# Slot lists by one-hot products instead of scatters; weight casts and projection steps spread over attention

## The edit

The two lists in DRAM, their fills and the 32 scatters go. In their place VectorE builds, in group 7, a one-hot matrix of every token's row in its block and of its block, TensorE multiplies them (32 small matmuls), and VectorE takes the lists from the sums. The casts of W1 and Wo2 are issued one at a time, one for every seven units, two of sixteen Wo2 pieces in each group; the output projection's weights come in four pieces. The plan of projection steps is filled at an even rate, with one unit of rest after each pair of banks.

```diff
-    plan = [[] for _ in range(128)]
-    at = 0
+    runs = []
     for i in range(0, len(seq), 2):
         two = tuple(seq[i:i + 2])
         kind = two[0][0]
         for part in range(n_parts(kind)):
-            n = n_steps(kind)
             for phase in range(2):
-                for u in range(0, n, 2):
-                    plan[at] = [(two, part, phase, v) for v in range(u, min(u + 2, n))]
-                    at += 1
-
-        at += 1 if kind in ("NQ", "NK") else 2
-    assert at <= 128
-    return plan
+                runs += [(two, part, phase, u) for u in range(n_steps(kind))]
+
+        runs.append(None)
+
+    def spread(rate):
+        plan, at, credit = [[] for _ in range(128)], 0, 0.0
+        for n in range(124):
+            credit = min(credit + rate, 3.0)
+            if at < len(runs) and runs[at] is None:
+                at += 1
+                continue
+            while at < len(runs) and runs[at] and credit >= 1 and len(plan[n]) < 2:
+                if plan[n] and plan[n][-1][:3] != runs[at][:3]:
+                    break
+                plan[n].append(runs[at])
+                at += 1
+                credit -= 1
+        return plan, at >= len(runs) - 1
+
+    rate = 1.0
+    while not spread(rate)[1]:
+        rate += 0.01
+    return spread(rate)[0]
...
-        def sp_ffn_lists(sy, p):
-            lo = p * NSLOT
-            with nc.allow_non_contiguous_dma(reason="slot lists"):
-                sy.dma_start(out=idxg[:, :], in_=perm_g[bass.ds(lo, NSLOT), :].rearrange(
-                    "(b p) o -> p (b o)", p=128)).then_inc(f_ix, 16)
...
             sy.wait_ge(s_F, n_groups)
             sy.dma_start(out=bos[:, :], in_=bo_h[:, :]).then_inc(s_bos, 16)
-            sy.wait_ge(s_wo2c, 16 * 8)
-            for c in range(8):
-                sy.dma_start(out=wo2[:, c * 4096:(c + 1) * 4096], in_=wo2bf[c]).then_inc(s_wo2, 16)
+            sy.wait_ge(s_wo2c, 16 * 16)
+            for c in range(16):
+                sy.dma_start(out=wo2[:, c * 2048:(c + 1) * 2048], in_=wo2bf[c]).then_inc(s_wo2, 16)
 
             sy.wait_ge(s_O, 32)
+            sy.wait_ge(f_ix, 1)
...
-            done = 0
             for g in range(NP):
                 if g + 2 < NP:
 
                     ge.wait_ge(s_F, pos_last[g] + 1)
                     load_w(g + 2)
-                for c in range(16):
-                    if c % 4 == 0:
-                        ge.wait_ge(s_P, 128 * g + 8 * c + 1)
-                    cast_w1(done)
-                    done += 1
-                if g == 1:
-                    ge.wait_ge(s_dst, 1)
-                    ge.wait_ge(s_fl, 32)
-                    for tt in range(16):
-                        for table in (perm_g, perm_s):
-                            ge.indirect_dma_start(
-                                out=table, out_offset=bass.IndirectOffsetOnAxis(desti[:, tt:tt + 1], 0),
-                                in_=tokid[:, tt:tt + 1], in_offset=None).then_inc(s_prm, 16)
-                if g == 3:
-                    for c in range(8):
-                        ge.dma_start(out=wo2bf[c], in_=wo2_h[c]).then_inc(s_wo2c, 16)
-                if g == 2:
-                    ge.wait_ge(s_xbs[0], 16 * 8)
-                    ge.wait_ge(s_xbs[1], 16 * 8)
-                    ge.wait_ge(s_rt, 16)
-                    ge.dma_start(out=wo[:, :], in_=wo_h[:, :]).then_inc(s_wo, 16)
-
+                for c in range(18):
+
+                    ge.wait_ge(s_P, 128 * g + 7 * c + 1)
+                    if c % 9 == 8:
+                        ge.dma_start(out=wo2bf[2 * g + c // 9], in_=wo2_h[2 * g + c // 9]).then_inc(s_wo2c, 16)
+                    else:
+                        cast_w1(16 * g + c - c // 9)
+                    if g == 2 and c % 4 == 3:
+                        if c == 3:
+                            ge.wait_ge(s_xbs[0], 16 * 8)
+                            ge.wait_ge(s_xbs[1], 16 * 8)
+                            ge.wait_ge(s_rt, 16)
+                        lo = 2048 * (c // 4)
+                        ge.dma_start(out=wo[:, lo:lo + 2048], in_=wo_h[:, lo:lo + 2048]).then_inc(s_wo, 16)
...
+            def lists(k):
+
+                if k == 0:
+                    te.wait_ge(s_li, 1)
+                    te.wait_ge(s_E, n_ve)
+                for tt in range(4 * k, 4 * k + 4):
+                    for h in range(2):
+                        ins = te.matmul(fb[h][:, 0:54], oneR[h * 64:h * 64 + 64, tt * 128:(tt + 1) * 128],
+                                        oneB[h * 64:h * 64 + 64, tt * 54:(tt + 1) * 54],
+                                        start=(tt == 0), stop=(tt == 15))
+                if k == 3:
+                    ins.then_inc(s_lp, 1)
...
+                if g == NP - 1 and 40 <= r < 48:
+                    lists((r - 40) // 2)
...
+        def ve_onehot(ve, link, R, B):
+
+            for tt in range(16):
+                ve.tensor_scalar(out=R[:, tt * 128:(tt + 1) * 128], in0=iota, scalar1=srow[:, tt:tt + 1],
+                                 scalar2=None, op0=ALU.is_equal)
+            b4 = B[:, :].rearrange("p (t k b) -> p t k b", k=3, b=NBLK)
+            link(ve.tensor_tensor(out=b4[:, :, 0, :], in0=sblk[:, :].unsqueeze(2).to_broadcast([128, 16, NBLK]),
+                                  in1=iota[:, 0:NBLK].unsqueeze(1).to_broadcast([128, 16, NBLK]),
+                                  op=ALU.is_equal))
+            ve.tensor_scalar(out=b4[:, :, 1, :], in0=b4[:, :, 0, :], scalar1=rowid, scalar2=None, op0=ALU.mult)
+            return ve.tensor_tensor(out=b4[:, :, 2, :], in0=b4[:, :, 0, :],
+                                    in1=iota[:, 0:16].unsqueeze(2).to_broadcast([128, 16, NBLK]), op=ALU.mult)
+
+        def ve_lists(ve, link, total, tok, out):
+
+            link(ve.scalar_tensor_tensor(out=tok[:, :], in0=total[:, 36:54], scalar=128.0, in1=total[:, 18:36],
+                                         op0=ALU.mult, op1=ALU.add))
+            link(ve.scalar_tensor_tensor(out=out[:, :], in0=total[:, 0:18], scalar=-float(T), in1=tok[:, :],
+                                         op0=ALU.mult, op1=ALU.add))
+            link(ve.tensor_scalar(out=idxs[:, :], in0=out[:, :], scalar1=float(T), scalar2=None, op0=ALU.add))
+            ve.tensor_copy(out=idxg[:, :], in_=tok[:, :]).then_inc(f_ix, 1)
...
-                ve.tensor_copy(out=desti[:, :], in_=dsel[:, :]).then_inc(s_dst, 1)
+
+                link(ve.tensor_scalar(out=lm[:, :], in0=dsel[:, :], scalar1=1.0 / 128,
+                                      scalar2=0.5 / 256 + 0.5, op0=ALU.mult, op1=ALU.add))
+                link(ve.tensor_scalar(out=sblk[:, :], in0=lm[:, :], scalar1=8388608.0, scalar2=None,
+                                      op0=ALU.add))
+                link(ve.tensor_scalar(out=sblk[:, :], in0=sblk[:, :], scalar1=8388609.0, scalar2=None,
+                                      op0=ALU.subtract))
+                link(ve.scalar_tensor_tensor(out=srow[:, :], in0=sblk[:, :], scalar=-128.0, in1=dsel[:, :],
+                                             op0=ALU.mult, op1=ALU.add))
+                ve.sem_inc(s_dst, 1)
...
+                if g == NP - 1 and r == 22:
+                    ve.wait_ge(s_io, 16)
+                    ve_onehot(ve, link, oneR, oneB).then_inc(s_li, 1)
+                if g == NP - 1 and r == 56:
+                    ve.wait_ge(s_lp, 1)
+                    link(ve.tensor_copy(out=lsum[:, :], in_=fb[0][:, 0:54]))
+                    link(ve.tensor_tensor(out=lsum[:, :], in0=lsum[:, :], in1=fb[1][:, 0:54], op=ALU.add))
+                    ve_lists(ve, link, lsum, ltok, lout)
```

More of the change, by code:

```diff
@@ L108, in build @@
     w1_h = nc.dram_tensor("w1_c", [NE * 16, 128, 2048], F32, kind="ExternalInput").ap()
-    wo2_h = nc.dram_tensor("wo2_c", [8, 128, 4096], F32, kind="ExternalInput").ap()
+    wo2_h = nc.dram_tensor("wo2_c", [16, 128, 2048], F32, kind="ExternalInput").ap()
     bo_h = nc.dram_tensor("bo_b", [128, D], F32, kind="ExternalInput").ap()
@@ L119, in build @@
     w1bf = nc.dram_tensor("w1bf", [NE * 16, 128, 2048], BF16, kind="Internal").ap()
[L120 to L124, removed]
+    wo2bf = nc.dram_tensor("wo2bf", [16, 128, 2048], BF16, kind="Internal").ap()
+    cf = np.zeros((128, 145), dtype=np.float32)
     cf[:, 0:128] = np.eye(128)
@@ L127, in build @@
     cf[:, 136:144] = CAP * np.arange(8) - 1.0
+    cf[:, 144] = np.arange(128)
+    iota_c = nc.inline_tensor(np.ascontiguousarray(np.broadcast_to(np.arange(128, dtype=np.float32), (128, 128))),
+                              name="iota_c").ap()
     cf_c = nc.inline_tensor(cf, name="cf_c").ap()
@@ L134, in build @@
     cb_c = nc.inline_tensor(cb, name="cb_c").ap()
-    tok_c = nc.inline_tensor((np.arange(16)[None, :] * 128 + np.arange(128)[:, None])
-                             .astype(np.int32), name="tok_c").ap()
     ctx = ExitStack()
@@ L143, in sb @@
             return stack.enter_context(nc.sbuf_tensor(name, [128, cols], dt))
-        constf = sb(ctx, "constf", 144, F32)
```

(114 more changed lines are left out.)

## The computation

```python
xn  = layernorm(x)                          # x: 4 x 4096 x 1024
att = layernorm(relu(mha(xn) @ Wo + bo))    # 16 heads of 64, softmax, all 4096 keys
expert = argmax(xn @ Wr.T)                  # one of 8 experts for a token
inter  = gelu(xn @ W1[expert] + b1[expert]) # 1024 -> 4096
ffn = layernorm(inter @ Wo2 + bo2 + xn) * gamma + beta
out = x + att + ffn
```

## Where the time went without the edit

| | |
|---|---|
| time, median of 3 runs | 2018.76 us (1974.92, 2018.76, 2174.73) |
| the profiled execution: its time | 1975.09 us |
| its span, slowest core | 1973.5 us (cores 1935.5 to 1973.5) |
| mean granted TensorE clock of the cores | 0.960 to 0.971 |
| TensorE matmuls busy | 1715.9 us (87%) |
| ScalarE busy | 1362.4 us (69%) |
| VectorE busy | 724.1 us (37%) |
| exponentials (L1064) | 1024, 1128 ns each; 130.5 us of idle time before them |
| waits of TensorE put down to "issue" | 52.9 us at the value matmuls, 44.7 us at the scores |
| copy of a V bank (L1166) | 687 ns |
| chain that ended last | PE 74%, issue 9%, DVE 7%, ACT 7% |
| DMA rate in the span's slices of 49 us | 3 to 292 GB/s, mostly 196 to 235 in the FFN |

### Its profile

How to read it: one execution, slowest core, us unless ns; L and a number is a source line. 1 busy time by engine, 2 the same in 40 slices (tenths; PEclk the granted TensorE clock), 3 DMA queues, 4 the chain that set the end, 5 groups by cost and what they waited for, 6 DMA issues and landing times.

```text
span 1973.5 us, 42947 instructions; the slowest of 8 cores (1935.5 to 1973.5 us)
## 1 busy us (share of the span) xinstructions
PE 1715.9 (87%) x15720; PEld 978.0 (50%) x15720; DVE 724.1 (37%) x1304; ACT 1362.4 (69%) x1540; POOL 348.9 (18%) x382
## 2 busy tenths in 40 slices
PE   4888998844998997979999998878879999999995
PEld 4664454422455454445445454333356666666652
DVE  4652444422344343225244344224701212342223
ACT  4767999843999997979999999996653332233220
POOL 1110001041100001000000000000140443444335
PEclk9889999976999998989999999999989999999998
DMA  8974534463336428994342425722485776566642
GB/s 215 241 184 60 85 47 70 76 43 3 71 76 103 87 44 97 109 124 75 60 87 45 86 45 130 182 54 86 160 292 168 235 227 209 196 209 227 196 143 102
DMA packets 58078, 244.06 MB, mean 124 GB/s; under 512 B 13680, under 2 KB 14064, under 8 KB 54416
## 3 DMA queue, kind: packets, MB, share of 16 engines
q0 software_dynamic: 25584, 138.07, 37.1%
q1 hardware_dynamic: 31712, 102.79, 16.7%
q10 hardware_dynamic: 576, 0.36, 0.1%
HBM read 295.55 MB, written 106.07 MB: 204 GB/s over the span
## 4 chain that ended last, share of the span: by engine, by line
PE 74%; issue 9%; DVE 7%; ACT 7%; DMA 2%; another core or an unknown queue 1%; DVEq 0%; ACTq 0%; POOL 0%; POOLq 0%; SPq 0%
PE acc L870 20%; PE sc L859 13%; PE zp L671 13%; PE yp L684 12%; PE fb L771 7%; PE fb L776 5%; ACT P L1064 4%; DVE stA L1297 1%; DVE stB L1298 1%; PE fb L786 1%; ACT rt L1075 1%; DMA xt<-xseq 1%; PE fb L736 1%; DMA tokid<-tok_c 1%; DVE rt L1371 1%
## 5 line engine op out<-in xcount | busy, mean ns | idle before, releaser
L1064 ACT ACTIVATE P<-sc,negm 128x1024 bf16<-128x1024 f32 x1024 | 1070.3, 1128 | 130.5 <-PE sc L859 70.2
L870 PE MATMUL acc<-P,V 64*128 64x512 bf16 x4096 | 637.4, 381 | 84.6 <-issue 52.9
L859 PE MATMUL sc<-QT,KT 64*128 64x512 bf16 x2048 | 411.5, 383 | 82.3 <-issue 44.7
L870 PEld LDWEIGHTS acc<-P,V 64*128 64x128 bf16 x4096 | 224.4, 94 | 205.4 <-issue 123.7
L671 PE MATMUL zp<-xeT,w1r 128*128 128x288 bf16 x2048 | 291.7, 288 | 13.7 <-ACT xeT L965 7.4
L976 ACT ACTIVATE hT<-zp,small 128x288 bf16<-128x288 f32 (+2 forms) x256 | 120.1, 469 | 244.3 <-PE zp L671 233.5
L859 PEld LDWEIGHTS sc<-QT,KT 64*128 64x128 bf16 x2048 | 124.5, 94 | 322.6 <-issue 290.0
L684 PE MATMUL yp<-wo,hT 128*128 128x512 bf16 x1088 | 271.5, 379 | 0.0
L671 PEld LDWEIGHTS zp<-xeT,w1r 128*128 128x128 bf16 x2048 | 200.8, 98 | 109.1 <-issue 16.1
L589 POOL DMA_DIRECT2D w1bf<-w_c x128 | 61.9, 492 | 921.4 <-ACT P L1064 836.4
L771 PE MATMUL fb<-xnT,wqkv 64*128 64x512 bf16 x1344 | 209.3, 379 | 0.0
(11 more groups left out here) (137 smaller groups left out, 1278.2 us busy)
## 6 DMA issues: line engine op xcount, KB each, us to landing
w1bf<-w_c POOLq DMA_DIRECT2D x128, 512.0 KB
w1r<-w1bf SPq DMA_DIRECT2D x128, 512.0 KB
xt<-xseq SPq DMA_DIRECT2D x32, 512.0 KB, 6.6
xb_scr<-xnf POOLq DMA_DIRECT2D x16, 512.0 KB, 8.5
wo2bf<-wo_c POOLq DMA_DIRECT2D x8, 1024.0 KB, 62.2
wo<-wo2bf SPq DMA_DIRECT2D x8, 1024.0 KB, 27.8
res_scr<-rt SPq DMA_DIRECT2D x16, 512.0 KB
xn_scr<-xnf POOLq DMA_DIRECT2D x16, 256.0 KB, 7.1
```

Of the source, the lines that this page charges most:

```text
L859: ins = te.matmul(sc[n % 2][:, h * 512:(h + 1) * 512], KT[g % 2][h * 64:(h + 1) * 64, c * 128:(c + 1) * 128], QT[g % 2][h * 64:(h + 1) * 6 ...
L870: return te.matmul(acc[h][:, :], V[(n // 128) % 2][lo:lo + 64, c * 192 + h * 64:c * 192 + h * 64 + 128], P[n % 6][lo:lo + 64, h * 512:(h + ...
L1064: se.activation(out=P[n % 6][:, :], in_=sc[n % 2][:, :], func=AF.Exp, bias=negm[g % 2][:, :], scale=0.125).then_inc(s_P, 1)
```

## Forecast, written ahead of the run

ScalarE's exponentials were taken as the clock through attention, TensorE just below. Terms of -56, -20, -5, +5 and +8 us sum to minus 68 us from 1975, about 1907 us, range 1875 to 1950.

## Measured

The kernel after takes 1879.88 us (median; 1876.95 to 1904.07), the kernel before 1999.05 us with the run made beside it (1974.92 to 2174.73). The ratio is 0.95, with a 95% interval of 0.9473 to 0.9527. The medians include executions in which the cores of a die ran slower, and the ratio leaves these out (1974.92 and 1979.34 us are left of before), so the comparison to make is some 1977 against 1879 us. In the profiled executions the slowest core's span went from 1973.5 us to 1877.9 us, 95.6 us less; all eight cores lie between 1866.0 and 1877.9 us.

What follows compares the result with a forecast made beforehand.

Steps and rivals of the forecast that it cites:

- The burst of casts: Attention, 765 to 920 us: eight 1 MB casts of the second weight matrix go; 27 us lost, 20 taken back.
- the costs: Three added: one-hot products in the last group, nothing; shorter rest after bank pairs, plus 5 us; late reload, plus 8 us.
- The scatters: Attention, 410 to 480 us: removing 32 indirect scatters ends ScalarE stops of 45.32 and 11.97 us; minus 56 us.
- The even plan of projection steps: Other attention groups: evener projection steps and casts should trim small losses, minus 5 us.
- the shorter rest after a pair of banks: Attention: rest shrinks from two units to one, while two bank copies of 0.69 us must end in it; plus 5 us.
- The one-hot lists: Last attention group: the one-hot products sit where there are no projections, so they cost nothing.
- The late reload of Wo2: Output projection: 8.4 MB reload moves there ahead of residual stores, 19 MB in all, 65 to 95 us; plus 8 us.
- The slower case of the forecast: Bank waits stall TensorE 0.5 us in all 113 pairs, late reload holds the FFN 40 us: about 2011 us.

## Looking back

### Why the prediction was right, and which of its terms were mis-sized

The forecast was 1907 us, 68 us less than 1975; the kernel took 1879.88 us. The direction and the two places where time was to be won hold up in the traces; the gain was undersized by some 27 us. Two terms were mis-sized. The burst of casts was put at 20 us and the groups that held it lost 35 us of length; the costs were put at 13 us, and no more than 5 us can be found, whose cause is another than the forecast's. The main cause of the gain is that idle time of ScalarE in attention is gone: 130.5 us stood ahead of the exponentials before, 41.3 us after. Two places of the old kernel held most of it, the stretch with the 32 scatters in group 1 (group g is the g-th pair of heads, 128 exponentials) and the stretch with the burst of eight 1 MB casts in groups 3 and 4. That is what the traces show; that each of the two edits alone would bring its part was not tried, since no run changed one without the other.

**The scatters (forecast 56 us off).** Group 1 went from 203.9 to 143.7 us on the slowest cores, 60.2 us, and from 187.1 to 144.2 us in the mean of the eight cores. The forecast had ScalarE stop after the scatters are issued; the trace has the stop begin with the first of them, in the last quarter of group 1. The timeline of the kernel before, core 7, shows GpSimd's first and last scatter and TensorE's waits. TensorE stopped at 418.2 us, 2 us after the first scatter was issued, and its next matmul came when the last was issued:

```profile
416.15 1.05 POOL L607 DMA_INDIRECT perm_g<-tokid,desti  x1 [0.35 <-issue]
...
454.52 0.96 POOL L607 DMA_INDIRECT perm_s<-tokid,desti  x1 [0.27 <-issue]
...
455.36 1.04 PE L870 MATMUL acc<-P,V 64*128 64x512 bf16 x4 [37.13 <-issue]
...
464.34 0.61 PE L859 MATMUL sc<-QT,KT 64*128 64x512 bf16 x2 [5.81 <-issue]
```

Is this a lack of DMA bandwidth? From 418 to 455 us the core's DMA engines were busy all the time (share 1.00) at only 43 GB/s. In the last part it isn't that. ScalarE's second stop ran from 464.1 to 476.1 us, and the DMA view of 458 to 475 us has nothing in it:

```profile
DMA  0000000000000000000000000000000000000000
...
DMA packets 0, 0.00 MB, mean 0 GB/s; under 512 B 0, under 2 KB 0, under 8 KB 0
```

So the compute engines waited from 465 to 475.7 us while this core's DMA engines moved nothing that the trace shows. They went on together, when the lists were read back, which waits for all 32 scatters:

```profile
475.72 0.38 SPq L423 DMA_DIRECT2D idxg<-perm_g  x1
475.99 1.29 DVE L1166 CAST V<-fb 128x512 bf16<-128x512 f32 x2 [57.78 <-remote]
```

The landing of the core's own scatters can't be all of it: on core 1 the lists were read back at 460.8 us, and ScalarE still stopped from 473.1 to 484.8 us. The forecast took the hole as one thing that goes with the scatters, and it went. The strongest rival is that the burst of four W1 casts just ahead of the scatters, or the old plan of projection steps, made it. Groups 5 and 6 of the kernel before are the control: they have the same fours and the same kind of plan and no scatters, and took 137.1 and 139.3 us on the same core; in group 5, seven of the eight cores took 137.0 to 137.6 us and one 143.3 us. That speaks for the scatters, but it is an argument between groups, not an experiment. What of the scatters stops the core, their issue by GpSimd, their 4-byte writes, or what other cores do meanwhile, stays open. The Trainium skill (DMA: Bandwidth & Descriptors, Specifications) states that below 512 B an SDMA engine does read-modify-write; no run here shows whether that matters.

**The burst of casts (forecast 20 us off).** This is the term that failed most in size: groups 3 and 4 got shorter by 35.4 us on the slowest cores, and by 33 us in the mean of the eight. The forecast took one window, 765 to 920 us, saw 27 us lost there and took back 20. The 7 us it kept back had no ground in a row, and the window missed what lay ahead of it. The burst was issued from 749.5 us on, inside group 3, where ScalarE idled 2.5 us in the 100 units ahead of it and 17.3 us in the 28 behind it. So group 3 (from 643 us) loses nearly as much as group 4 (from 797.5 us): both had 154 us, and the undisturbed length was to be had from group 5, 137.1 us. Read so, the trace of before would have said 34 us (154.5 + 154.1 - 2 x 137.1). Nor was anything left behind: both groups now take what group 5 takes.

The mechanism can be read from the traces more closely than the forecast did. TensorE's long waits in the burst have no semaphore behind them:

```profile
762.08 1.03 PE L870 MATMUL acc<-P,V 64*128 64x512 bf16 x4 [5.09 <-issue]
...
776.03 0.39 PE L859 MATMUL sc<-QT,KT 64*128 64x512 bf16 x2 [4.06 <-issue]
...
790.40 1.03 PE L870 MATMUL acc<-P,V 64*128 64x512 bf16 x4 [4.07 <-issue]
```

The profile of the kernel before has a DMA queue of kind "instruction", q8: 141 packets and 2.31 MB, 16 KB each. Its packets set beside those waits, worked out from the trace:

```
q8 packet of 16 KB, from - to us     TensorE resumes
759.72 - 760.93                      762.08
773.79 - 775.06                      776.03
787.93 - 789.34                      790.40
```

Over the eight cores of the kernel before, attention has 72 waits of TensorE above 1.5 us that end in "issue", 302 us in all. Of these, 64 end 0.8 to 1.6 us after such a packet has landed, although one comes only every 12 us; the other eight all lie in the scatters' stretch. Groups 3 and 4 hold 46 of the 72, 22 us a core. In the kernel after, three are left on eight cores, 8 us in all. All three end 1.3 to 1.5 us after a packet, and they lie in group 2, where a piece of the projection's weights is now cast right behind a piece of W1. The reading that fits is that TensorE waited for its own instructions, whose packet comes late when casts stand in the DMA engines; the profile doesn't say whose instructions a packet holds, and no run took the burst alone away. The cast packets of 32 KB took 4.7 us each in the burst (median; half of them 4.5 to 4.9), against 2.4 us in group 5, and the waits shown are 4.1 to 5.1 us. By the Trainium skill (DMA: Bandwidth & Descriptors, Queues, rings and completion order) a DMA engine goes round the queues that have work, a packet at a time. If so, a refill would wait about one packet, and the two sizes should be near each other, as they are here.

The waits are not the whole loss. In groups 3 and 4 of core 7 the long ones sum to 23.1 us. The rest goes with the clock: for some 4 us behind a stop it is down (0.50 from 762 to 766 us, the 1.2 GHz level), a set of four value matmuls takes 1.03 to 1.08 us there where 0.61 us is usual, and TensorE is busy 12.7 us longer in the two groups than after the change. Together that is 36 us, for 35.4 us lost.

**The even plan of projection steps (forecast 5 us off, and 5 us on for the shorter rest after a pair of banks).** Both were guesses, and both are about nothing in the time. Where neither a burst nor the scatters act, in group 5, a group went from 137.1 to 136.4 us, and that includes casts one by one for casts in fours. TensorE's waits for copies of the banks do come to some 5 us over the attention of the kernel after, the longest 0.6 us, but the lengths of the groups don't show them. The rest had shrunk for part of the pairs only: where a bank holds norms, the old plan too left one unit free.

**The one-hot lists (forecast nothing).** Right: group 7 takes 131.8 us for 131.6. VectorE spends 16 x 282 ns on the row matrix, TensorE 32 matmuls of 184 ns, both in a group whose ScalarE is busy 129.5 of 131.8 us.

**The late reload of Wo2 (forecast 8 us on).** This step failed. The reload did move into the output projection, and the forecast's traffic was right: 76.6 us at 261 GB/s are 20 MB, for 19 forecast. But it cost nothing there (76.6 us before and after) and did not reach the FFN. SyncE's issues in the kernel after (reload, first four W1 pieces, the pieces behind them):

```profile
1257.69 12.86 SPq L486 DMA_DIRECT2D wo<-wo2bf  x16
1270.93 5.63 SPq L493 DMA_DIRECT2D w1r<-w1bf  x4
...
1339.97 41.93 SPq L507 DMA_DIRECT2D w1r<-w1bf  x16
```

The last piece of the reload landed at 1287.5 us and the first four W1 pieces by 1293.4 us, 42 us ahead of the FFN (1335.6 us). The FFN grew all the same, by 5.0 us between the slowest cores, 3.2 us in the mean of the eight. What shows there are waits for the W1 pieces behind the first four. TensorE after, then before, at the start of the FFN:

```profile
1348.79 5.06 PE L683 MATMUL zp<-xeT,w1r 128*128 128x288 bf16 x40 [2.79 <-DMA w1r<-w1bf]
...
1362.72 7.56 PE L683 MATMUL zp<-xeT,w1r 128*128 128x288 bf16 x40 [5.33 <-DMA w1r<-w1bf]
...
1383.12 1.14 PE L683 MATMUL zp<-xeT,w1r 128*128 128x288 bf16 x8 [1.61 <-DMA w1r<-w1bf]
```

```profile
1449.66 2.12 PE L671 MATMUL zp<-xeT,w1r 128*128 128x288 bf16 x16 [0.48 <-DMA w1r<-w1bf]
...
1478.97 1.14 PE L671 MATMUL zp<-xeT,w1r 128*128 128x288 bf16 x8 [0.21 <-DMA w1r<-w1bf]
```

That is 9.7 us of waits for W1 pieces after, 0.7 us before, partly given back where the kernel before had waits of 3.37 us for "issue" and some 2 us for ScalarE. In the mean of the eight cores they are 6.1 us after and 3.9 us before. These pieces are issued 4.4 us after the FFN has started in both kernels, 52 us after the reload has landed in the kernel after, so the reload does not explain them; why they grew stays open.

So the account on the slowest cores is: forecast -56, -20, -5, +5, +8; read from the traces -60, -35, -2 for the other groups with both plan terms in it, and +5 in the FFN that the reload does not explain, with another -3 ahead of attention that no term named. All the misses go one way (4, 15, 2, 3 and 3 us), and the measured time lies 5 us above the foot of the range, 1875 us. The slower case of the forecast, 2011 us, takes off 61 us for the gains, which leaves the 20 us of the burst out without a word; with them its own terms give 1991 us.

### What to carry to other kernels

When an engine idles and no semaphore of the program ends the wait, look at the DMA queues of kind "instruction" beside it: as the traces here read, in a long unrolled program a burst of large transfers delays the engine's own code, here 4 to 5 us a time, though the transfers are far off the critical path and the engine's data is all there. Issue such background transfers one at a time, paced by the work: the 128 W1 casts and 16 Wo2 casts now land in 5.4 and 6.2 us, and the two groups that held the burst are 18 us shorter each. No run shows that pacing alone brings this. To size such a term, take the length of a quiet group of the same work and subtract it from every group the burst touches, not from the one window in which it was noticed.

### What the traces showed that was not expected

- The scatters' stretch stops the core longer than its DMA traffic lasts: ScalarE stood for 45.32 and 11.97 us on core 7, and from 458 to 475 us no DMA packet of this core moved. The sum varies between cores of one profile from 30 to 69 us of idle time in group 1 (50 to 74 us in groups 1 and 2 together), though all issue the same 32 scatters in about 40 us.
- TensorE's granted clock fell with its idling: 0.59 over the 70 us in which it worked 15 us, against 0.98 and 1.00 in the stretches on either side, and 0.50, the 1.2 GHz level, from 458 to 465 us. The value matmuls after the stop took 1.04 and 1.08 us for a set of four where 0.61 us is usual. It cost little, since by 480 us ScalarE was again the limit.
- A chain of small VectorE instructions now stands out. In group 1 of the kernel after, ScalarE idles once for 6.4 us, on every core: the slot arithmetic, some 30 dependent instructions of 0.18 us at 0.28 us intervals, stands in front of the copy that frees the accumulators. It was 3.5 us before on core 7. The four instructions that were added, for one that went, put the copy 1.2 us later; the chain also starts 1.2 us later against the group, and the step from the copy to the exponential takes 0.6 us more.

```profile
303.68 0.18 DVE L1350 SCALAR_TENSOR_TENSOR srow<-sblk,dsel 128x16 f32<-128x16 f32 x1
304.19 0.69 DVE L1360 COPY stA<-acc 128x512 f32<-128x512 f32 x1 [0.33 <-DVE srow L1350]
...
307.19 1.12 ACT L1096 ACTIVATE P<-sc,negm 128x1024 bf16<-128x1024 f32 x1 [6.38 <-PE sc L871]
```
